# Maximum and subtraction of the second attention's softmax taken over two score banks at once

**Profile.** How to read it: one execution, slowest core, us unless ns; L and a number is a source line. 1 busy time by engine, 2 the same in 40 slices (tenths; PEclk the granted TensorE clock), 3 DMA queues, 4 the chain that set the end, 5 groups by cost and what they waited for, 6 DMA issues and landing times. The chain is left out here.

```text
span 570.5 us, 13973 instructions
## 1 busy us (share of the span) xinstructions
PE 413.2 (72%) x5062; PEld 304.9 (53%) x5062; DVE 371.7 (65%) x920; ACT 262.8 (46%) x548; POOL 298.7 (52%) x554
## 2 busy tenths in 40 slices
PE   4566898999862623999997358888888872567664
PEld 4334555666551522999997125556555552344443
DVE  3335577776755186478775255788888754789982
ACT  1133566666540412666654035676676661322220
POOL 2684566776414604776752664667774114264531
PEclk9977999999995555999999667999999995878895
DMA  6695000000004200233351000000000000000000
GB/s 196 237 309 214 3 2 3 0 0 2 3 1 138 86 0 21 70 84 77 92 60 47 19 20 20 11 16 17 20 21 2 2 2 1 0 10 9 21 18 18
DMA packets 22155, 26.69 MB, mean 47 GB/s; under 512 B 3296, under 2 KB 17520, under 8 KB 21712
## 3 DMA queue, kind: packets, MB, share of 16 engines
q1 hardware_dynamic: 18512, 20.54, 11.2%
q0 software_dynamic: 2496, 5.12, 4.5%
q10 hardware_dynamic: 1088, 0.26, 0.2%
HBM read 17.73 MB, written 8.18 MB: 45 GB/s over the span
## 5 line engine op out<-in xcount | busy, mean ns | idle before, releaser
L1372 POOL DMA_INDIRECT e_rows_in<-modulated_rows,e_token_i x46 | 49.1, 1068 | 41.2 <-DVE e_token_i L1507 25.0
L960 DVE TENSOR_REDUCE b_nmax<-b_S 128x4 f32<-128x512 f32 x64 | 43.4, 679 | 22.2 <-PE b_S L1115 22.2
L1043 ACT ACTIVATE b_prob<-b_prob 128x512 f32<-128x512 f32 x64 | 40.5, 632 | 30.1 <-DVE b_prob L962 29.9
L1124 PE MATMUL b_T<-con,b_prob 128*128 128x128 f32 x256 | 41.8, 288 | 11.3 <-ACT b_pT L1029 11.3
L1029 ACT COPY b_pT<-b_T 128x512 f32<-128x512 f32 x64 | 37.3, 583 | 27.4 <-PE b_T L1124 27.3
L1625 ACT ACTIVATE e_hid<-e_H,b1T 128x256 f32<-128x256 f32 x92 | 36.1, 477 | 29.2 <-PE e_H L1720 29.1
L1124 PEld LDWEIGHTS b_T<-con,b_prob 128*128 128x128 f32 x256 | 29.7, 146 | 33.0 <-ACT b_prob L1043 16.3
L451 POOL COPY a_V<-a_vtok 32x128 f32<-32x128 f32 (+1 forms) x128 | 36.7, 287 | 18.1 <-ACT a_gz L638 12.9
L962 DVE TENSOR_TENSOR b_prob<-b_S,b_nmax 128x512 f32<-128x512 f32 x64 | 44.3, 692 | 2.2
L667 ACT ACTIVATE a_prob<-a_prob 128x512 f32<-128x512 f32 x48 | 30.3, 631 | 24.5 <-DVE a_prob L533 24.1
L1234 POOL DMA_INDIRECT pair_rows<-expert_rows,place x32 | 33.8, 1056 | 14.0 <-issue 7.3
(11 more groups left out here) (351 smaller groups left out, 1115.6 us busy)
## 6 DMA issues: line engine op xcount, KB each, us to landing
expert_rows<-e_y SPq DMA_DIRECT2D x23, 128.0 KB, 1.8
rows<-modulation SPq DMA_DIRECT2D x1, 2048.0 KB, 10.7
w<-in_L_ffn_W SPq DMA_DIRECT2D x1, 2048.0 KB, 15.7
expert_rows<-w SPq DMA_DIRECT2D x1, 2048.0 KB, 8.3
gates<-modulation SPq DMA_DIRECT2D x2, 512.0 KB, 4.9
e_rows<-modulation SPq DMA_DIRECT2D x1, 1024.0 KB, 4.7
modulated_rows<-e_hrow SPq DMA_DIRECT2D x2, 512.0 KB, 3.2
out<-x SPq DMA_DIRECT2D x8, 128.0 KB, 1.8
```

Of the source, the lines that this page charges most:

```text
L960: link(nc.vector.tensor_reduce(mx, s3, AX, ALU.max))
L1043: nc.scalar.activation(prob[:, k % 4, :], prob[:, k % 4, :], ACT.Exp).then_inc(s_prob, 1)
L1124: last = nc.tensor.transpose(bankT[:, P * i:P * i + P], prob[:, r, P * i:P * i + P], ident)
L1372: nc.gpsimd.indirect_dma_start(rows_in[j % NX][:, t, :], None, m["h_dram"], bass.IndirectOffsetOnAxis(token_i[:, 2 * j + t:2 * j + t + 1], 0),
```

**Timings so far.**

| what | value |
|---|---|
| time, median of 3 runs | 571.14 us (569.31 to 573.81) |
| the profiled execution's own time | 572.12 us |
| its span | 570.5 us |
| first and last maximum of the second attention start at | 331.1 and 464.2 us |
| busy from 396.1 to 412.8 us (16.7 us, one sequence) | PE 14.14, DVE 14.02, ACT 11.38, POOL 12.41 us |
| granted TensorE clock in that stretch | 1.00 |
| maximum of one bank (L960), mean | 679 ns, x64 |
| turning one unit (L1124), four matmuls | 0.6 to 0.66 us |

**Computes.**

```python
def _block_local_attn(q, k, v, window):
    ...
    scores = jnp.einsum('bhnqd,bhnkd->bhnqk', qb, k2) * scale
    scores = jnp.where(mask[None, None], scores, jnp.asarray(-1e+30, scores.dtype))
    p = jax.nn.softmax(scores, axis=-1)
    out = jnp.einsum('bhnqk,bhnkd->bhnqd', p, v2)
    return out.reshape(B, H, T, D)
```

**Modification.** One call now serves two neighbouring units: the four score banks become one tensor, the maximum is taken over banks p and p+1 in one operation of 8 heads, and so is the subtraction, which signals 2 instead of 1. It runs in the even slots only. It waits for the turning of unit n-3, which frees the second of its two slices of `prob`; the first used to wait for unit n-4.

```diff
-        nmax = sb("nmax", [P, 2, 4])
+        nmax = sb("nmax", [P, 2, 8])
...
-        bankS = [pb(f"S{p}") for p in range(4)]
+        banks = ctx.enter_context(nc.psum_tensor("b_S", [P, 4, 512], F32))
+        bankS = [banks[:, p, :] for p in range(4)]
...
             def softmax_shift(n, b, k):
+
                 p = k % 4
                 dve.wait_ge(s_scores, 2 * b + k // 4 + 1)
-                s3 = bankS[p][:].rearrange("p (h k) -> p h k", h=4)
-                mx = nmax[:, p % 2, :]
+                s3 = banks[:, p:p + 2, :].rearrange("p a (h k) -> p (a h) k", h=4)
+                mx = nmax[:, p // 2, :]
                 link(nc.vector.tensor_reduce(mx, s3, AX, ALU.max))
-                wait(dve, s_tr, n - 3)
-                nc.vector.tensor_tensor(prob[:, p, :].rearrange("p (h k) -> p h k", h=4), s3,
-                                        mx.unsqueeze(2).to_broadcast([P, 4, KW]), ALU.subtract).then_inc(s_shift, 1)
+                wait(dve, s_tr, n - 2)
+                nc.vector.tensor_tensor(prob[:, p:p + 2, :].rearrange("p a (h k) -> p (a h) k", h=4), s3,
+                                        mx.unsqueeze(2).to_broadcast([P, 8, KW]), ALU.subtract).then_inc(s_shift, 2)
...
             def slot(b, k, par):
-                if has(b, 0, B):
+                if k % 2 == 0 and has(b, 0, B):
                     softmax_shift(NU * b + k, b, k)
```

**Estimate beforehand.** In the second attention's loop TensorE was taken to have no slack in the first half, so the late unit 0 costs 1.2 us a sequence; seven sequences give +8.4 us on 571.1, 579.5, rounded to 579 us, range 571 to 585.

**Effect.** Slower: a run takes 2.3% more time than it did.

The changed kernel takes 583.91 us, the median of 4 runs (582.18 to 586.87), against 571.01 us before, the median of 4 runs too. The ratio is 1.0226, with a 95% interval of 1.0162 to 1.0290: 12.9 us more. The profiled execution of the changed kernel spans 580.8 us, 10.3 more than that of before.

A forecast was written before the change was run, and what follows sets the result against it.

The forecast's parts named there:

- VectorE's price: Second attention, VectorE: 256 more elements cost 267 ns, so 1.23 us for the subtraction over 1,024 and 1.21 for the maximum.
- The saving of 0.3 us a pair: Second attention, VectorE: a pair takes about 0.3 us less than two units, 1.2 us a sequence, some 9 over eight.
- The late hand-over: Unit 0 is ready only with unit 1: first subtraction ends 2.6 us after the scores instead of 1.5, about 1.05 later.
- No slack in the first half: TensorE is practically never idle from projection to last mask, so a late projection delays the next scores by about 1.0 us.
- the sum: Second attention: +1.2 us a sequence from the late hand-over, counted for seven sequences, +8.4 us on 571.1.
- The last sequence: Second attention's final sequence has no projection for a successor, so it was left out and seven sequences were counted.
- Sequence 0: First sequence of the second attention, counted among the seven that each take 1.2 us longer.
- The way to the other side: TensorE and ScalarE catch up, VectorE's saving shows where it set the pace: 566 us; faster by over 1%: chance 0.12.

**Why the prediction was right, and where it fell short.**

It forecast slower, 579 us (571 to 585); measured were 583.91 us against 571.01, near the upper end. The main cause is the one that it named: VectorE hands over unit 0 only together with unit 1, so TensorE's projection waits 1.93 us for its input instead of 0.80, and the first half of a sequence takes 9.68 us instead of 8.60. Point by point:

- **VectorE's price.** An operation over 1,024 elements was put at 1.21 us (maximum) and 1.23 us (subtraction), from 425 ns for 256 elements and 692 for 512. Measured: 1.217 and 1.225 us. The saving of 0.3 us a pair was the difference of added durations; from the first start to the last end a pair takes 2.53 us instead of 2.73, 0.2 us less, since the second unit's maximum used to start before the first's subtraction had ended. VectorE's busy time fell by 7.1 us, and the kernel became slower all the same.
- **The late hand-over.** Put at 1.05 us; measured 1.13 (2.66 us after the scores instead of 1.53). That lateness alone is enough was shown: with VectorE working bank by bank and only the even unit's signal held back, the kernel took 590.69 us. That it is the pair of units 0 and 1 was shown from both sides: with only that pair merged 582.05 us, with only that pair split again 575.88 us.
- **No slack in the first half.** A first half was to grow by about 1.0 us and a second by 0.2; measured at full clock +1.08 (8.60 to 9.68) and +0.15 (7.94 to 8.09). Over sequences 1 to 6 that is 7.0 us without what the clock cost, where the sum had 7.2. In the second half TensorE's wait of 0.81 us ahead of the last mask was used up, as the sum had it. With hT, the projection's input, brought ahead of the exponential of unit 0 the first half was back at 8.60 us.
- **The last sequence.** It was left out of the sum, since it has no projection for a successor. Its first half grew all the same, from 7.24 to 8.35 us: ScalarE's copy comes behind the late exponential there too, and TensorE waits 0.83 us for it. That step of the prediction failed, at the price of about 1 us.
- **The clock.** The sum shifted the work behind the projection unchanged, at full clock. This was the step that was missing, and the larger one: in three first halves of sequences 1 to 6 the granted clock fell to 0.50 after TensorE's longer wait, and they took about 11.2 us instead of 9.7, 4.6 us together. With useless matmuls in that wait the clock held at 1.00 in all six of these halves, and the median was 579.78 us.
- **Sequence 0.** It was counted like the others, with +1.2 us; in the two profiled executions it became 3.6 us shorter. In 2.5 of them, its second half, the clock was back at 1.00, where it had been 0.59; the other 1.1 us lie in its first half, at a low clock in both, and their cause wasn't tested.
- **The total.** The spans of the two profiled executions lie 10.3 us apart: 7.0 in sequences 1 to 6 at full clock, 4.6 from the clock, 1.1 in the last sequence, -3.6 in sequence 0, and 1.2 of a later start ahead of the change. That this is within 2 us of the forecast sum of 8.4 is in part luck, for the missing term and the gain in sequence 0 largely cancelled. The medians lie 12.9 us apart, so they don't cancel alike in every execution.
- **The way to the other side**, that ScalarE and TensorE catch up and the time falls to 566 us, didn't come about: ScalarE's wait before the first exponential became 1.47 us, where it was 0.35.

Open: with hT ahead of the exponential the changed kernel still took 580.14 us. In the trace of its slowest execution (span 581.3 us, 10.8 over the kernel before) 4.3 us of that lie between the first and the last scores, in second halves of 8.33 us instead of 7.94 and in two halves at a lowered clock; 2.6 lie ahead of the first scores and 3.9 behind the last. What lowers the clock there wasn't tested, and in the last sequence it fell also in the run with the useless matmuls. Nor is it seen where the kernel with units 0 and 1 split lost its last 0.5%.

**What to carry to other kernels.**

Merging operations saved little here, 0.2 us of VectorE's time for four operations made into two, but it hands the first result over only with the second, here 1.1 us later. Before merging, look at what the first result releases: where the consumer's next task in its fixed order is itself awaited by an engine without slack, the merge loses, and where the consumers have slack, as with the later pairs here, it changes little. A new idle stretch on TensorE should be counted with the chance that the work behind it runs at half the clock, here about one in two.

**What the runs showed of the hardware.**

A wait of 1.93 us on TensorE, in a stretch where it had been busy before and was busy after, was followed in about half the cases (ten of eighteen, waits of 1.93 to 2.19 us) by a granted clock of 0.50. In the half shown the fall began about 1 us after TensorE had begun again and lasted about 3 us; in two of the ten it lasted about twice as long, and these halves took 12.70 and 12.55 us. Waits of up to 1.03 us in the same place were followed by no fall in eighteen cases. With ten matmuls of no use (1.26 us) in the longer wait the clock stayed at 1.00 in the six halves concerned. A wait of this length isn't the only way to a fall: with the projection's input brought ahead in the changed kernel, one came behind waits of 1.12 and 0.84 us close together. And a maximum or a subtraction that reads two neighbouring PSUM banks in one operation costs what its number of elements suggests: 1.217 and 1.225 us for 1,024, against 0.679 and 0.692 for 512. A maximum that follows a subtraction starts 0.08 us before that one has ended (339.84 and 339.92 us), so two units' worth of work took 2.73 us in four operations and 2.53 in two.
